# Recommendation model: nine tables by 512-column products over two periods, 17 features gathered in five groups

**Trace summary.** The page is one execution under the profiler, slowest core; times in us unless marked ns, Lnnn a source line. Parts: engine busy times, 40 slices in busy tenths (PEclk is TensorE's granted clock), DMA queues, the critical chain, the costliest instruction groups (busy, mean ns, idle before and its releaser), DMA issues.

```text
span 434.1 us, 14111 instructions
## 1 busy us (share of the span) xinstructions
PE 358.2 (83%) x6104; PEld 320.2 (74%) x6104; DVE 262.9 (61%) x767; ACT 169.0 (39%) x357; POOL 253.6 (58%) x269
## 2 busy tenths in 40 slices
PE   0039877969989998999959998999899989849766
PEld 0036665759879988898959997898799877637656
DVE  0049987958896759575963869676947452221430
ACT  1023431514461537143811546154614382472331
POOL 0178877774777777737772677657773777710000
PEclk9999998979999999899989999999989989967998
DMA  3545762473342244314241424334430212200000
GB/s 104 169 158 183 205 233 77 83 241 68 89 103 79 74 80 91 89 41 92 76 79 49 74 71 100 81 60 78 98 82 26 57 52 56 57 14 3 2 2 2
DMA packets 23730, 36.65 MB, mean 84 GB/s; under 512 B 7827, under 2 KB 16147, under 8 KB 23669
## 3 DMA queue, kind: packets, MB, share of 16 engines
q1 hardware_dynamic: 14828, 16.29, 16.8%
q0 software_dynamic: 8192, 16.79, 13.9%
q10 hardware_dynamic: 650, 2.69, 1.6%
HBM read 35.74 MB, written 0.01 MB: 82 GB/s over the span
## 4 chain that ended last, share of the span: by engine, by line
PE 71%; DVE 10%; issue 6%; DMA 5%; ACT 5%; SPq 3%; ACTq 0%; DVEq 0%
PE found L341 17%; PE found L343 15%; PE gram L369 13%; PE acc L404 11%; PE acc L414 7%; DVE onehot L696 6%; PE turned L356 4%; PE acc L389 4%; DMA table<-in_tbl 3%; SPq L267 2%; DMA ids_row<-in_one_hot_ids 2%; DVE embed L712 2%; ACT zpairs L550 1%; DVE zpairs L735 1%; DVE low L678 1%
## 5 line engine op out<-in xcount | busy, mean ns | idle before, releaser
L322 POOL DMA_INDIRECT gathered<-in_tbl,index_all x256 | 252.5, 986 | 126.8 <-issue 74.4
L341 PE MATMUL found<-onehot,high 125*128 125x256 f32 (+1 forms) x588 | 175.9, 327 | 44.5 <-DVE onehot L696 41.5
L696 DVE TENSOR_SCALAR onehot<-ids_row,row_no 125x256 fp32r<-125x256 int32 (+1 forms) x588 | 190.7, 391 | 4.4 <-PE found L343 3.3
L343 PE MATMUL found<-onehot,low 125*128 125x256 f32 (+1 forms) x588 | 164.4, 308 | 0.8 <-issue 0.8
L341 PEld LDWEIGHTS found<-onehot,high 125*128 125x128 f32 x588 | 116.6, 198 | 54.0 <-DVE low L678 28.2
L343 PEld LDWEIGHTS found<-onehot,low 125*128 125x128 f32 x588 | 117.0, 199 | 5.1 <-issue 1.0
L369 PE MATMUL gram<-embed 128*32 128x27 f32 x4096 | 56.9, 198 | 15.7 <-issue 8.4
L369 PEld LDWEIGHTS gram<-embed 128*32 128x32 f32 x4096 | 47.8, 112 | 26.7 <-issue 21.6
L404 PE MATMUL acc<-zpairs,w1p 128*128 128x256 f32 (+1 forms) x216 | 51.9, 381 | 0.0
L404 PEld LDWEIGHTS acc<-zpairs,w1p 128*128 128x128 f32 x216 | 41.8, 210 | 5.6
L720 DVE COPY_PREDICATED slots<-mask,gram 128x192 f32<-128x192 int32 x32 | 11.9, 373 | 53.2 <-ACT slots L544 50.7
(11 more groups left out here) (26 smaller groups left out, 130.2 us busy)
## 6 DMA issues: line engine op xcount, KB each, us to landing
ids_row<-in_one_hot_ids SPq DMA_DIRECT2D x40, 256.0 KB
gathered<-in_tbl,index_all POOLq DMA_INDIRECT x256
table<-in_tbl ACTq DMA_DIRECT2D x4, 500.0 KB
table<-in_tbl SPq DMA_DIRECT2D x4, 500.0 KB
w1p<-in_w_pairs SPq DMA_DIRECT2D x1, 768.0 KB
dense_t<-in_x_t SPq DMA_DIRECT2D x1, 768.0 KB
table<-in_tbl SPq DMA_DIRECT2D x1, 625.0 KB
table<-in_tbl ACTq DMA_DIRECT2D x1, 625.0 KB
```

The costliest lines, as they stand in the source:

```text
L322: nc.gpsimd.indirect_dma_start(gathered[:, group % N_ROWS, n, :], None, tables[GATHERED[g]], bass.IndirectOffsetOnAxis(ap=index_all[:, gro ...
L341: nc.tensor.matmul(found[q % 2][:, 0:width, :], high[k][:, c, :], columns_of_step, start=(c == 0), stop=False)
L343: nc.tensor.matmul(found[q % 2][:, 0:width, :], low[k][:, c, :], columns_of_step, start=False, stop=(c == CHUNKS[k] - 1)).then_inc(onehot_ ...
L696: nc.vector.tensor_scalar(onehot[:, step % RING:step % RING + width, :], ids, row_no[0:OH_K, row:row + 1], None, ALU.is_equal).then_inc(on ...
```

**Starting point.**

| | us |
|---|---|
| median of 3 runs (432.8 to 440.32) | 437.02 |
| the profiled execution, its time | 435.94 |
| the profiled execution, its span | 434.1 |
| TensorE matmuls busy | 358.2 |
| GpSimd busy | 253.6 |
| VectorE busy | 262.9 |
| ScalarE busy | 169.0 |

**Computes.**

```python
e = jnp.stack([tbl_0[ids[:, 0]], ..., tbl_25[ids[:, 25]]], axis=1)   # 2048 x 26 x 128, f32
ss = jnp.einsum('bfd,bgd->bfg', e, e)                    # products of features with each other
sd = jnp.einsum('bfd,bd->bf', e, r_dense_features)       # and with the dense features
z = concatenate([r_dense_features, sd, ss[:, iu, ju]])   # upper triangle only
h = jnp.concatenate([z, r_dense_features], axis=1)
h = jnp.maximum(h @ W_top1 + b_top1, 0.0)                # 607 -> 512
h = jnp.maximum(h @ W_top2 + b_top2, 0.0)                # 512 -> 256
y = h @ W_top3                                           # 256 -> 1
```

**Modification.** Table 4 is gathered and no longer looked up: nine tables, 74 steps; 17 gathered features, in groups of 4, 4, 3, 3 and 3. Every lookup step has 512 columns, and the 74 steps of a set (two periods) are spread over two periods, 40 steps in the first and 34 in the second. The group buffers hold two tiles; the one-hot ring holds six of 512 columns (before, eight of 256), `fixed` three periods. In the opening ScalarE makes 13 of the 74 one-hots in two instructions each (abs of id minus row number, then relu of one minus that). All tables are loaded by one queue, each load after the second last has landed, with the ids behind each.

```diff
-NT, NP = B // TILE, B // PAIR
-ONE_HOT = (2, 12, 17, 18, 19, 20, 24, 25, 0, 4)
-CHUNKS = (8,) * 8 + (10,) * 2
+SET = 2 * PAIR
+NT, NP, NB = B // TILE, B // PAIR, B // SET
+ONE_HOT = (2, 12, 17, 18, 19, 20, 24, 25, 0)
+CHUNKS = (8,) * 8 + (10,)
 OH_K = 125
 GATHERED = tuple(f for f in range(F) if f not in ONE_HOT)
 NO, NG = len(ONE_HOT), len(GATHERED)
 FIRST = tuple(sum(CHUNKS[:k]) for k in range(NO + 1))
 STEPS = FIRST[NO]
-RING = 8
+RING = 6
 N_STAGED = 9
-N_ROWS = 10
 N_IDS = 3
@@ -49,36 +49,52 @@
 OH_CHUNKS = 8
-FIRST_STEPS = 2 * STEPS
-GAPS = {"turn_a0": 2, "turn_a1": 4, "turn_a2": 2, "turn_a3": 10, "gram_a0": 8, "layer_1a": 4, "gram_a1": 6,
-        "layer_1b": 4, "turn_b0": 2, "turn_b1": 4, "turn_b2": 2, "turn_b3": 8, "gram_b0": 4, "layer_2": 4,
-        "gram_b1": 12, "layer_3": 8}
+GROUPS = (4, 4, 3, 3, 3)
+GROUP_AT = tuple(sum(GROUPS[:g]) for g in range(len(GROUPS)))
+N_GROUPS = len(GROUPS)
...
+GAPS = {"turn_a0": (1, 1), "turn_a1": (1, 1), "turn_a2": (1, 1), "turn_a3": (1, 1), "turn_a4": (4, 5),
+        "gram_a0": (4, 5), "layer_1a": (2, 2), "gram_a1": (3, 5), "layer_1b": (2, 2),
+        "turn_b0": (1, 2), "turn_b1": (1, 2), "turn_b2": (1, 3), "turn_b3": (1, 4), "turn_b4": (4, 0),
+        "gram_b0": (2, 0), "layer_2": (2, 0), "gram_b1": (5, 0), "layer_3": (4, 0)}
...
+def by_scalar(step):
+    k, c, q = step_place(step)
+    return q < NO and (c == 3 or c == 7 and k % 2 == 1)
...
-        gathered = sb("gathered", [128, N_ROWS, 4, D], F32)
-        fixed = sb("fixed", [128, NO, 2, PAIR], F32)
+        gathered = sb("gathered", [128, 2, NG, D], F32)
+        fixed = sb("fixed", [128, NO, 3, PAIR], F32)
...
-        ids_row = sb("ids_row", [128, N_IDS, 2, PAIR], I32)
-        onehot = sb("onehot", [OH_K, RING, PAIR], F32R)
+        ids_row = sb("ids_row", [128, N_IDS, SET], I32)
+        onehot = sb("onehot", [OH_K, RING, SET], F32R)
+        distance = sb("distance", [OH_K, SET], F32)
...
+            for k in range(NO):
+                if k >= 2:
+                    sp.wait_ge(table_loaded[k - 2], 16)
+                load_table(sp, k)
+                load_ids(k)
+                if k == 3:
+                    sp.dma_start(ident[:], identity).then_inc(consts_loaded, 16)
+                    sp.dma_start(mask[:], over_mask).then_inc(consts_loaded, 16)
...
-            for group in range(4 * NT):
-                if group >= N_ROWS:
-                    before = group - N_ROWS
-                    pool.wait_ge(turned_ready[before % 2], before // 2 + 1)
-                for n in range(4):
-                    g = 4 * (group % 4) + n
-                    nc.gpsimd.indirect_dma_start(
-                        gathered[:, group % N_ROWS, n, :], None, tables[GATHERED[g]],
-                        bass.IndirectOffsetOnAxis(ap=index_all[:, group // 4, g:g + 1], axis=0),
-                    ).then_inc(rows_landed[group % N_ROWS], 16)
+            for tile in range(NT):
+                for g in range(N_GROUPS):
+                    group = N_GROUPS * tile + g
+                    if tile >= 2:
+                        before = group - 2 * N_GROUPS
+                        pool.wait_ge(turned_ready[before % 2], before // 2 + 1)
+                    for r in range(GROUP_AT[g], GROUP_AT[g] + GROUPS[g]):
+                        nc.gpsimd.indirect_dma_start(
+                            gathered[:, tile % 2, r, :], None, tables[GATHERED[r]],
+                            bass.IndirectOffsetOnAxis(ap=index_all[:, tile, r:r + 1], axis=0),
+                        ).then_inc(rows_landed[group % (2 * N_GROUPS)], 16)
...
-                width = 2 if first < FIRST_STEPS else 1
-                for step in range(first, end, width):
-                    u, k, c, q = step_place(step)
+                for step in range(first, end):
+                    k, c, q = step_place(step)
                     if c == 0:
                         if q >= 2:
                             pe.wait_ge(lookup_kept, q - 1)
-                        if u == 0:
+                        if q < NO:
                             pe.wait_ge(low_ready, k + 1)
-                    pe.wait_ge(onehot_ready, step + width)
-                    columns_of_step = onehot[:, step % RING:step % RING + width, :]
-                    nc.tensor.matmul(found[q % 2][:, 0:width, :], high[k][:, c, :], columns_of_step,
+                    if by_scalar(step):
+                        pe.wait_ge(onehot_by_act, made_by_scalar(step + 1))
+                    else:
+                        pe.wait_ge(onehot_ready, step + 1 - made_by_scalar(step + 1))
+                    nc.tensor.matmul(found[q % 2][:], high[k][:, c, :], onehot[:, step % RING, :],
                                      start=(c == 0), stop=False)
-                    nc.tensor.matmul(found[q % 2][:, 0:width, :], low[k][:, c, :], columns_of_step,
-                                     start=False, stop=(c == CHUNKS[k] - 1)).then_inc(onehot_used, width)
+                    nc.tensor.matmul(found[q % 2][:], low[k][:, c, :], onehot[:, step % RING, :],
+                                     start=False, stop=(c == CHUNKS[k] - 1)).then_inc(onehot_used, 1)
...
+            def make_one_hot(k, c):
+                step, n = FIRST[k] + c, made_by_scalar(FIRST[k] + c)
+                if c == 3:
+                    act.wait_ge(ids_loaded[k % N_IDS], 16 * (k // N_IDS + 1))
+                if step >= RING:
+                    act.wait_ge(onehot_used, step - RING + 1)
+                if n > 0:
+                    act.wait_ge(onehot_by_act, n)
+                row = CHUNK_AT[CHUNKS[k]] + c
+                nc.scalar.activation(distance[:], ids_row[0:OH_K, k % N_IDS, :], ACT.Abs,
+                                     bias=minus_row_no[0:OH_K, row:row + 1]).then_inc(distance_ready, 1)
+                act.wait_ge(distance_ready, n + 1)
+                nc.scalar.activation(onehot[:, step % RING, :], distance[:], ACT.Relu, bias=one[0:OH_K, :],
+                                     scale=-1.0).then_inc(onehot_by_act, 1)
...
+                        if u % 3 == 2:
+                            nc.scalar.copy(fixed[:, k, 2], found[q % 2][:, 0:PAIR])
+                            ins = nc.scalar.copy(fixed[:, k, 0], found[q % 2][:, PAIR:SET])
                         else:
-                            if q % NO == 0:
-                                act.wait_ge(fixed_placed, 2 * (q // NO))
-                            ins = nc.scalar.copy(fixed[:, q % NO, (q // NO + 1) % 2], found[q % 2][:, 0])
+                            ins = nc.scalar.copy(fixed[:, k, u % 3:u % 3 + 2].rearrange("p u n -> p (u n)"),
+                                                 found[q % 2][:])
                         ins.then_inc(lookup_kept, 1)
...
-            for k in (1, 3, 5, 7):
-                load_table(act, k)
-            for k in range(3):
-                split_high(k)
+            split_high(0)
+            act.wait_ge(row_numbers_ready, 2)
+            split_high(1)
             for k in range(NO):
-                keep_lookups(2 * FIRST[k], 2 * FIRST[k + 1])
-                if k + 3 < NO:
-                    split_high(k + 3)
-                if k == 2:
-                    load_table(act, 9)
-                if k == 4:
+                make_one_hot(k, 3)
+                if k > 0:
+                    keep_lookups(FIRST[k - 1], FIRST[k])
+                if k + 2 < NO:
+                    split_high(k + 2)
+                if k % 2 == 1:
+                    make_one_hot(k, 7)
+                if k == 5:
                     keep_turned(0, 0)
-                if k == 6:
+                if k == 7:
                     keep_turned(0, 2)
-                if k == NO - 2:
+                if k == NO - 1:
                     act.wait_ge(dense_loaded, 16)
                     place_fixed(0, 0, NO - 2)
+            keep_turned(0, 4)
+            keep_lookups(FIRST[NO - 1], FIRST[NO])
             place_fixed(0, NO - 2, NO)
...
-                    nc.vector.tensor_scalar(onehot[:, step % RING:step % RING + width, :], ids,
+                    nc.vector.tensor_scalar(onehot[:, step % RING, :], ids_row[0:OH_K, q % N_IDS, :],
                                             row_no[0:OH_K, row:row + 1], None, ALU.is_equal
-                                            ).then_inc(onehot_ready, width)
+                                            ).then_inc(onehot_ready, 1)
```

More of the change, by code:

```diff
@@ L157, in build @@
         row_no = sb("row_no", [128, sum(CHUNK_AT)], F32)
+        minus_row_no = sb("minus_row_no", [128, sum(CHUNK_AT)], F32)
+        one = sb("one", [128, 1], F32)
         counting = sb("counting", [128, max(CHUNKS)], F32)
@@ L176, in build @@
         gram = [ctx.enter_context(nc.psum_tensor(f"gram{i}", [128, 512], F32)) for i in range(2)]
-        found = [ctx.enter_context(nc.psum_tensor(f"found{i}", [128, 2, PAIR], F32)) for i in range(2)]
+        found = [ctx.enter_context(nc.psum_tensor(f"found{i}", [128, SET], F32)) for i in range(2)]
```

(78 more changed lines are left out.)

82 lines of the change are left out of this document (42 added, 40 removed).

**Estimate beforehand.** GpSimd's 34 gathers per period, 42.5 us, become the floor, with TensorE at about 43 us. Five periods save 10 us and the opening 7 us: 437 - 10 - 7 = 420 us, 8 in 10 between 408 and 432.

**After the run.** New time over old: 0.960, so faster.

The changed kernel takes 417.31 us (median of 4 runs, 415.74 to 419.68) against 435.86 us before (4 runs beside it, 432.8 to 440.32); the ratio is 0.960, with a 95% interval from 0.951 to 0.969. The ratios given here leave disturbed executions out, so one can differ from the quotient of two medians. The forecast was 420 us, 408 to 432.

The account below looks back on a forecast made before the run.

Parts of the forecast that it names:

- A period gets 2 us shorter: Steady periods: 44.5 us expected instead of 46.5 us, 2 us less per period, over five periods 10 us.
- The step price of 0.22 us: TensorE's lookups: a 512-column product taken at about 0.22 us, so 37 steps of two take 16 us per period.
- 42.5 us of gathers become the floor, and each engine waits for the other: Steady periods: GpSimd's 34 gathers at 1.25 us are the floor; shallower buffers and uneven steps cause mutual waits, giving 44.5 us.
- The opening gains 6 to 8 us, by one table less and by ScalarE's one-hots: Opening: one table of ten fewer and 13 of 74 one-hots moved from VectorE to ScalarE give 6 to 8 us.
- the sum: Whole kernel: 437 us less 10 us for five periods and 7 us for the opening makes 420 us.
- The last periods hardly change, the earlier stop of gathering costs 1 us: Last periods, without lookups: hardly any change; the earlier stop of gathering ahead may cost 1 us.
- The fifth period: One of the five periods counted in the forecast, each expected to be 2 us shorter.

**Why the prediction was right in size and partly wrong in its reasons.**

Main cause. The kernel gets faster, 417.3 us against 435.9 us, mostly because TensorE, which sets the pace of the periods before and after, has less lookup work: one table of ten is gathered instead of looked up. With that one table's one-hots and products cut to 16 columns in the periods of the kernel before, and nothing else changed, four periods took 178.8 us in the trace. They took 185.9 us before (182.8 and 183.8 us in two other kernels with all the lookups) and 178.2 us with the whole change, 7.7 us of the 16.8 us between the two traces. Of the 7.1 us that this took off, 6.6 us are TensorE's busy time. The whole time of that kernel, 430.9 us against 435.0 us with a scatter from 422.3 to 436.1 us, neither confirms nor refutes it. Another 7.1 us lie in the opening, which has 74 steps instead of 84, and 6.0 us in the period behind it.

- "A period gets 2 us shorter": measured 1.95 us (46.5 to 44.55 us). The terms: lookups 16.8 us a period, where 16 us had been taken, from 20.2 us; TensorE's busy time fell by 3.2 us, and its idle time rose by 1.3 us. The step price of 0.22 us was near the 0.227 us measured, but not for its reason: it came from a mean length of 421 ns, and lengths are modelled and mix products at both clock levels (0.39 and 0.63 us). The distance of the starts is the price.
- "42.5 us of gathers become the floor, and each engine waits for the other": this step failed. GpSimd waited 0.3 us for freed buffers in the four periods of the changed kernel (27.7 us before). With one gather per tile left out the periods stayed at 44.3 us (415.9 us in all). With 8.3 us of products left out per period the period fell to 41.8 us and the kernel took 412.0 us, only some 5 us less, since TensorE then waited for gathered rows (23.2 us). TensorE sets the period; the gathers are a second limit close behind, and would become the first as soon as TensorE gets faster. TensorE's idle time is not GpSimd's either: in four periods 7.6 us are waits for ScalarE's copies of turned groups (none before) and 7.0 us have no releaser in the profile (3.2 us before), while 6.4 us of waits for one-hots fell to 0.7 us.
- "The opening gains 6 to 8 us, by one table less and by ScalarE's one-hots": the first pair products come 7.1 us earlier. With ScalarE's one-hots given back to VectorE the kernel took 416.1 us, with the loads as they were before 416.0 us. Neither helps, so of the two reasons given one is refuted; that the nine tables and 74 steps instead of 84 bring the 7.1 us is what is left, and was not run by itself. (TensorE waited about as long as before for one-hots, 31.8 us against 35.0 us.)
- Missing from the sum: 7.9 us between the first pair products and the first layer, where the lookups cost nearly the same (92 steps x 0.24 = 22.1 us before, 46 x 0.45 = 20.7 us after). The kernel before stops there for 3.7 us with no releaser, and its next 24 products then cost 0.21 us each instead of 0.12, 2.2 us more; the granted clock is 0.50 from 94 to 98 us. The changed kernel stops for 1.25 us at most there and shows a clock of 1.00. Loads issued earlier, which halved the DMA traffic beside the stop, left it at 3.56 us. What it is, the traces suggest: this stop, one of 3.2 us in the periods before and the changed kernel's own of 2.37 and 2.18 us all stand behind an instruction of TensorE whose number is a multiple of 256 plus 193, and end 1.2 to 1.6 us after a 16 KB packet of the instruction queue has landed. TensorE had no instructions, it seems; no run tested it. Over the whole kernel such stops cost 10.3 us before and 11.2 us after, so the gain here is paid back elsewhere: 2.1 us more of them in the four periods, 1.8 us more behind.
- "The last periods hardly change, the earlier stop of gathering costs 1 us": wrong in size and cause. The first period without lookups became 4.6 us longer (38.1 against 33.5 us). The uneven spread leaves no lookup steps in the second half of every odd period, so that ScalarE's placing of looked-up features (2.2 us) now keeps TensorE waiting for 3.5 us. Moved half a period later, it cut the wait to 1.1 us and the stretch to 36.0 us (37.1 to 38.1 us in the others), so it is part of the 4.6 us and not all. Gathers are not the cause: with one gather per tile less the stretch stayed at 38.1 us.

The forecast of 420 us thus came within 3 us by luck in part. The opening and four of the periods were sized well (7 and 8 us forecast, 7.1 and 7.7 us measured). The fifth period, the one behind the opening, was put at 2 us and gave 6.0 us (7.9 gained, 1.9 lost); the last periods were put at nothing in the sum and cost 4.0 us (4.6 lost, 0.6 gained). These two misses cancelled.

On the price of a step a page can be set beside the trace. The Trainium skill, "TensorE: Matmul & The Clock Gate", section "Back-to-back issue gap", puts an isolated product of N columns at N divided by 2.4 GHz plus about 2.5 ns, which makes 216 ns of 512 columns and 109 ns of 256. The trace shows 0.225 us and 0.12 us, each a little more. For a stream of weight loads and products the same section gives about 131 ns at 512 columns; the rows here are such a stream, and their 0.225 us is far above it. The measurement decides.

**What to carry to other kernels.**

When two engines stand within a few microseconds of each other per period, a spacing that fits one of them proves nothing: relieve each in turn, and see whether the period moves. Filler work that is spread unevenly leaves bare the waits that it used to cover, so look at the phase that loses its filler before counting the saved work. When an engine stops with no releaser, count its instructions up to the stop: here the stops lie 256 instructions or a multiple of it apart, and halving the DMA traffic beside one of them took only 0.16 us off it. And a head start in an opening is worth what is left of it at the first milestone behind: here 12.7 us became 1.3 us.

**What the runs showed of the hardware.**

After 3.7 us without work, TensorE ran at the lower of its two levels (granted clock 0.50 from 94 to 98 us, 256 columns in 0.21 us instead of 0.12); by the spacing of its products the upper level was back at 99 us. Behind the stop of 3.2 us that ended at 223.8 us the products cost 0.12 us at first and 0.21 us from 225.6 us on. In the opening of the changed kernel products of 512 columns start 0.43 us apart until 26.9 us and 0.23 us apart from 27.2 us on. That is 1.2 GHz and then 2.4 GHz by the columns, although the granted clock of both stretches is given as 1.00:
```profile
20.00:27.00 7.00, 5.40 (x13) 4.29 (x14) 3.65 (x6) 4.06 (x7) 5.47 (x6) 1.00 0.57 183
28.00:41.00 13.00, 9.82 (x41) 7.11 (x39) 10.23 (x20) 7.18 (x10) 10.56 (x9) 1.00 0.58 176
```
A pause of 3.8 us before 44.1 us brought the 0.43 us back, until 47.6 us, and there the granted clock shows it, 0.53. So in this opening, which waits for loads, the products behind such a pause cost twice as much. The Trainium skill, "TensorE: Matmul & The Clock Gate", section "What's actually happening", knows these two levels, 1.2 and 2.4 GHz; by the spacing of the products the trace agrees.

TensorE's instructions arrive in packets of 16 KB, one for about 256 of them (48 packets for 12,420 instructions in the kernel before). In ten traces 62 stops of TensorE of over 0.2 us, up to 3.98 us, lie behind instructions numbered 193 above a multiple of 256, and each ends 1.2 to 1.6 us after such a packet has landed.

GpSimd's start depends on one small load. The kernel before issues its first gather at 20.5 us: the load of the indices (128 KB) took 19.5 us from issue to landing beside the four table loads of ScalarE's queue. In the changed kernel, where they are not ahead, a load of 136 KB took 3.3 us and the gathers start at 4.3 us; with only the order of loads changed in the kernel before they started at 3.8 us, and with the old order in the changed kernel at 20.7 us.
